# Attention q and k by one f32 transposition and transfers instead of a bf16 transposition for every pair of heads

### What is the reference?

```python
def exterior(p1, p2):
    parts = [p1[..., i] * p2[..., j] - p1[..., j] * p2[..., i] for i, j in _PAIRS]   # 6 pairs
    L = jnp.stack(parts, axis=-1)
    n = jnp.maximum(jnp.linalg.norm(L, axis=-1, keepdims=True), 1e-12)
    return L / n
q1 = (x_bigram @ W1_q).reshape(B, T, H, 4)        # B=8, T=512, H=16; q2, k1, k2 alike
L_q = exterior(q1, q2)
L_k = exterior(k1, k2)
JL_k = L_k @ _J6.T
attn = jnp.einsum('bqhc,bkhc->bhqk', L_q, JL_k) * 6.0 ** (-0.5)
attn = jax.nn.softmax(jnp.where(causal, attn, -jnp.inf), axis=-1)
v = (x @ W_v + b_v).reshape(B, T, H, d_head)
out = jnp.einsum('bhqk,bkhd->bqhd', attn, v).reshape(B, T, D)
return out @ W_o + b_o
```

### What does the change do?

The projections now fill two PSUM banks (7 for q, 5 for k). Lines are scaled and reordered (component before pair), so that one side of one tile of tokens is 96 columns; eight f32 transpositions a sequence bring q and k to PSUM with 96 rows. The split into three bf16 terms is done there, 96 x 512 for each side, and 24 transfers of 48 rows of 1 KB put the terms into their slots of `qkT`; the sync engine issues them (for the first sequence ScalarE issues the twelve of k). Copies of coordinates and of v move from ScalarE to VectorE. The z, the projections, the copies of the coordinates and the first products of sequence 0 move into the feed-forward ahead of attention; z is turned two sequences ahead. Storage is rearranged for that; `lines_a` and `lines_b` are the two parts of `lines`. The loops over sequences are unrolled.

```diff
-SLOT_HEADS = [4 * quad + x for quad in range(HEADS // 4) for x in (0, 2, 1, 3)]
+SLOT_HEADS = [4 * (r // 2) + 2 * half + r % 2 for half in range(2) for r in range(PAIRS)]
+SLOT_PARTS = ((0, 0, 0, 1, 1, 2), (2, 0, 1, 0, 1, 0))
+QK_LOADS = 2 * 2 * SLOTS
+HALF_ROWS = PAIRS * COMPS
 CHUNK_BLOCKS = ([(0, 0), (1, 512), (7, 960)], [(2, 0), (6, 384), (3, 512), (5, 832)], [(4, 0)])
...
+        def load_qk(e, b, side):
+
+            for x in range(3):
+                e.wait_ge(s("part_ready"), 6 * b + 3 * side + x + 1)
+                for slot in range(SLOTS):
+                    if SLOT_PARTS[side][slot] == x:
+                        for half in range(2):
+                            first = ROWS_B * half + COMPS * slot
+                            e.dma_start(qkT[b % 2][first:first + COMPS, :, T * side:T * side + T],
+                                        parts[HALF_ROWS * half:HALF_ROWS * (half + 1), side, x, :]).then_inc(s("qk_loaded"), 16)
...
+            def project(b, q, half, tiles):
+
+                if tiles[0] == 2 * half:
+                    if half == 0:
+                        e.wait_ge(s("turn_bank_free"), nt + b + 3)
+                    if b > 0:
+                        e.wait_ge(s(("q_split", "k_split")[half]), b)
+                rows = bank((7, 5)[half]).rearrange("p (v s i f) -> p v s i f", v=2, s=2, i=2)
+                for i in tiles:
+                    dst = rows[:, :, :, i % 2, :]
+                    e.matmul(dst, zT[q][:, 1 + P * i:1 + P * i + P], w_qk[:, :, :].rearrange("p v (s f) -> p v s f", s=2),
+                             start=True, stop=False, skip_group_check=True)
+                    ins = e.matmul(dst[:, :, 0, :], zT[q][:, P * i:P * i + P], w_qp[:, :, :], start=False, stop=True,
+                                   skip_group_check=True)
+                if tiles[-1] == 2 * half + 1:
+                    ins.then_inc(s("coord_bank"), 1)
...
+            def turn_side(b, side):
+
+                e.wait_ge(s("rows_ready"), b + 1)
+                if side == 0:
+                    e.wait_ge(s("v_copied"), 2 * b + 2)
+                elif inside(b + 1):
+                    e.wait_ge(s("turn_bank_free"), nt + b + 4)
+                for i in range(NT):
+                    n = 2 * (NT * side + i)
+                    ins = e.transpose(bank((7, 5)[side])[0:2 * HALF_ROWS, P * i:P * i + P],
+                                      rows_c[:, n:n + 2, :, :].rearrange("p n c r -> p (n c r)"), ident[:, :])
+                ins.then_inc(s(("q_turned", "k_turned")[side]), 1)
...
-                    def turn_qk(b, q, r):
-
-                        e.wait_ge(s("split"), 2 * b + 2)
-                        if r == 1:
-                            e.wait_ge(s("v_copied"), 2 * b + 2)
-                        elif not (isinstance(b, int) and b == 0 and r == 0):
-
-                            e.wait_ge(s("qk_copied"), PAIRS * b + r - (1 if r in (2, 3, 4) else 0))
-                        for side, src in enumerate((split_q, split_k)):
-                            dst = bank(QK_BANK[r]).bitcast(BF16)[0:QK_ROWS, T * side:T * side + T]
-                            for i in range(NT):
-                                rows = src[:, HEADS * i + 2 * r:HEADS * i + 2 * r + 2, :].rearrange("p h r -> p (h r)")
-                                ins = e.transpose(dst[:, P * i:P * i + P], rows[:, 0:QK_ROWS], ident_b[:, :])
-                        ins.then_inc(s("qk_turned"), 1)
...
+                            if b == 3:
+                                turn_z5(0, 0)
+                            if b == 5:
+                                project(0, 0, 0, (0, 1))
+                                project(0, 0, 1, (2, 3))
...
+                    value_rows(0, 0)
+                    turn_z5(1, 1)
+                    turn_side(0, 0)
+                    turn_side(0, 1)
+                    project(1, 1, 0, (0, 1))
+                    project(1, 1, 1, (2, 3))
+                    stage_gate(e, stage)
+                    e.wait_ge(s("att_bias"), 1)
...
+                        first = b == 0
                         scores(b, q, 0)
-                        turn_qk(b, q, 2)
-                        scores(b, q, 1)
-                        turn_qk(b, q, 3)
                         if not first:
                             weigh(b - 1, 1 - q, 4, 0)
-                        if not last:
-                            turn_z5(b + 1, 1 - q)
-                        scores(b, q, 2)
-                        turn_qk(b, q, 4)
+                        scores(b, q, 1)
                         if not first:
                             weigh(b - 1, 1 - q, 4, 1)
+                        scores(b, q, 2)
+                        if not first:
+                            weigh(b - 1, 1 - q, 5)
+                        if inside(b + 1):
+                            value_rows(b + 1, 1 - q)
                         scores(b, q, 3)
                         if not first:
-                            weigh(b - 1, 1 - q, 5)
-                        if not last:
-                            project(b + 1, 1 - q, 0)
+                            turn_pv(b - 1, 1)
                         scores(b, q, 4)
-                        if not first:
-                            turn_pv(b - 1, 1)
-                        turn_qk(b, q, 5)
-                        if not last:
-                            project(b + 1, 1 - q, 1)
+                        if inside(b + 2):
+                            turn_z5(b + 2, q)
                         scores(b, q, 5)
+                        weigh(b, q, 0, 0)
                         scores(b, q, 6)
+                        if inside(b + 1):
+                            turn_side(b + 1, 0)
+                        weigh(b, q, 0, 1)
+                        scores(b, q, 7)
+                        if inside(b + 1):
+                            turn_side(b + 1, 1)
                         if not first:
                             turn_att(b - 1)
-                        weigh(b, q, 0, 0)
-                        scores(b, q, 7)
-                        if not last:
-                            value_rows(b + 1, 1 - q)
-                        weigh(b, q, 0, 1)
-                        turn_qk(b, q, 6)
                         scores(b, q, 8)
+                        scores(b, q, 9)
                         if not first:
                             out_rows(b - 1)
-                        scores(b, q, 9)
-                        turn_qk(b, q, 7)
                         weigh(b, q, 1, 0)
                         scores(b, q, 10)
                         weigh(b, q, 1, 1)
                         scores(b, q, 11)
+                        if inside(b + 2):
+                            project(b + 2, q, 0, (0,))
+                        scores(b, q, 12)
                         weigh(b, q, 2)
-                        scores(b, q, 12)
+                        if inside(b + 2):
+                            project(b + 2, q, 0, (1,))
                         scores(b, q, 13)
+                        if inside(b + 2):
+                            project(b + 2, q, 1, (2,))
+                        scores(b, q, 14)
+                        if inside(b + 2):
+                            project(b + 2, q, 1, (3,))
+                        weigh(b, q, 3, 0)
+                        scores(b, q, 15)
+                        weigh(b, q, 3, 1)
+                        scores(b, q, 16)
                         turn_pv(b, 0)
-                        scores(b, q, 14)
-                        scores(b, q, 15)
-                        weigh(b, q, 3, 0)
-                        scores(b, q, 16)
-                        weigh(b, q, 3, 1)
-                        if not last:
-                            turn_qk(b + 1, 1 - q, 0)
                         scores(b, q, 17)
-                        if not last:
-                            turn_qk(b + 1, 1 - q, 1)
                     pairs(e, body, fixed=True)
...
+                            if u == 3 and inside(b + 1):
+                                guess_len(b + 1, 1 - q)
+                            if u == 5 and inside(b + 2):
+                                copy_z(b + 2, q)
+                            if u == 8 and b > 0:
                                 copy_att(b - 1)
-                            if not last:
-                                if u == 1:
-                                    copy_z(b + 1, 1 - q)
...
+            def copy_coord(b, half):
+
+                e.wait_ge(s("coord_bank"), 2 * b + half + 1)
+                src = bank((7, 5)[half]).rearrange("p (k g c) -> p k g c", k=4, c=4)
+                dst = coord[:, :, :, :].rearrange("p v (s g) c -> p (v s) g c", s=2)[:, :, 32 * half:32 * half + 32, 0:4]
+                e.tensor_copy(dst, src).then_inc(s("coord_copied"), 1)
...
+            def unit_rows(b):
+
+                e.wait_ge(s("inv_len"), b + 1)
```

(203 more changed lines are left out.)

284 lines of the change are left out of this document (87 added, 197 removed).

### What does the profiler show before the change?

The page is one execution under the profiler, slowest core; times in us unless marked ns, Lnnn a source line. Parts: engine busy times, 40 slices in busy tenths (PEclk is TensorE's granted clock), DMA queues, the critical chain, the costliest instruction groups (busy, mean ns, idle before and its releaser), DMA issues.

```text
span 749.1 us, 17696 instructions
## 1 busy us (share of the span) xinstructions
PE 603.1 (81%) x6668; PEld 409.4 (55%) x6668; DVE 545.9 (73%) x1414; ACT 406.1 (54%) x739; POOL 228.8 (31%) x300
## 2 busy tenths in 40 slices
PE   1889964536898989989898767888777899999775
PEld 1677753424464655646544357677555465565554
DVE  7998947754757658576574577899889677666695
ACT  4598848312777677777775672222276222222474
POOL 7255665120102011021000131677555312111253
PEclk9999995785999999999999977999999999999999
DMA  8401135000000000000000000000000000000012
GB/s 319 94 2 31 32 101 211 0 1 0 2 3 2 2 3 3 2 2 2 3 2 2 1 1 0 1 0 0 2 1 0 0 1 1 0 0 1 0 43 70
DMA packets 26127, 17.64 MB, mean 24 GB/s; under 512 B 18626, under 2 KB 24260, under 8 KB 25668
## 3 DMA queue, kind: packets, MB, share of 16 engines
q1 hardware_dynamic: 26052, 16.61, 7.2%
HBM read 12.41 MB, written 2.10 MB: 19 GB/s over the span
## 4 chain that ended last, share of the span: by engine, by line
PE 36%; DVE 20%; issue 20%; ACT 13%; DVEq 6%; POOLq 2%; POOL 1%; DMA 1%; ACTq 0%
ACT z L385 4%; PE ps L869 4%; PE ps L1071 3%; PE ps L1066 3%; PE ps L816 3%; ACT shared L1137 3%; DVE shared L1731 2%; DVEq L348 2%; PE ps L1057 2%; PE ps L1058 2%; PE ps L848 2%; DVE shared L1736 2%; POOLq L369 1%; PE ps L841 1%; DVE st L347 1%
## 5 line engine op out<-in xcount | busy, mean ns | idle before, releaser
L1232 ACT ACTIVATE shared<-ps 128x1024 f32<-128x1024 f32 x144 | 143.5, 1030 | 55.4 <-PE ps L848 54.2
L366 POOL TENSOR_TENSOR rstd<-arg,minus_half 128x4 f32<-128x4 f32 (+1 forms) x56 | 63.8, 1139 | 219.7 <-DVE arg L354 133.8
L385 ACT ACTIVATE z<-x_tile,shift,rstd 128x128 f32<-128x128 f32 (+1 forms) x192 | 78.3, 483 | 39.6 <-POOL shift L370 39.5
L1624 DVE COPY shared<-ps 100x1024 bf16<-100x1024 bf16 x64 | 44.2, 691 | 55.9 <-PE ps L816 55.9
L869 PE MATMUL ps<-shared 128*32 128x512 f32 (+7 forms) x1024 | 80.0, 421 | 0.0
L816 PE MATMUL ps<-ident_b,shared 128*100 128x128 bf16 x512 | 43.5, 232 | 23.3 <-DVE shared L1620 18.9
L848 PE MATMUL ps<-shared 36*64 36x448 bf16 (+7 forms) x1024 | 56.5, 288 | 0.0
L816 PEld LDWEIGHTS ps<-ident_b,shared 128*100 128x100 bf16 x512 | 34.9, 132 | 35.6 <-DVE shared L1620 20.2
L545 POOL TENSOR_TENSOR shared<-shared 128x128 f32<-128x128 f32 x8 | 3.2, 401 | 164.1 <-ACT shared L1245 164.1
L347 DVE BATCH_NORM_STATS2 st<-x_tile 128x6 f32<-128x128 f32 (+1 forms) x224 | 48.3, 278 | 0.1
L498 POOL TENSOR_TENSOR shared<-shared 128x512 f32<-128x512 f32 x32 | 35.5, 1110 | 41.1 <-ACT shared L1128 41.1
(11 more groups left out here) (192 smaller groups left out, 1426.1 us busy)
## 6 DMA issues: line engine op xcount, KB each, us to landing
shared<-in_zeros SPq DMA_DIRECT2D x2, 2048.0 KB, 10.1
shared<-in_x_blocks SPq DMA_DIRECT2D x4, 512.0 KB, 6.8
x_tile<-in_x SPq DMA_DIRECT2D x1, 2048.0 KB, 11.1
shared<-shared SPq DMA_DIRECT2D x16, 128.0 KB, 2.7
out_x<-x_tile SPq DMA_DIRECT2D x8, 256.0 KB, 2.3
late<-in_dft_f SPq DMA_DIRECT2D x1, 768.0 KB, 4.6
shared<-in_w_lin SPq DMA_DIRECT2D x1, 512.0 KB, 7.4
late<-in_dft_i SPq DMA_DIRECT2D x1, 512.0 KB, 5.3
```

The costliest lines, as they stand in the source:

```text
L366: ins = e.tensor_tensor(rstd[q][:, 0:k, :], arg[q][:, 0:k, :], minus_half[:, 0:k * NT].rearrange("p (k i) -> p k i", k=k), ALU.pow)
L385: ins = e.activation(z[q][:, i, :], x_tile[:, tile(seq(stage, b), i)], ACT.Identity, bias=shift[q][:, i:i + 1], scale=rstd[q][:, 0, i:i + 1])
L1232: e.activation(dst, src, ACT.Exp, scale=SCALE).then_inc(s("p_ready"), 1)
L1624: e.tensor_copy(qkT[q][0:QK_ROWS, r, :], bank(QK_BANK[r]).bitcast(BF16)[0:QK_ROWS, :]).then_inc(s("qk_copied"), 1)
```

### What were the times without the change?

| | before |
|---|---|
| time, median of 3 runs | 753.85 us (750.32 to 754.09) |
| profiled execution: its time / its span | 750.93 us / 749.1 us |
| busy share of the span, PE / DVE / ACT / POOL | 81% / 73% / 54% / 31% |
| mean granted TensorE clock | 0.936 |
| first to last exponential of attention | 177.1 to 421.4 us |
| DMA, mean over the span | 24 GB/s |

### Did it help?

New time over old: 1.048, so slower.

| | before | after |
|---|---|---|
| time, median | 753.97 us | 790.08 us |
| ratio, 95% interval | | 1.048 (1.044 to 1.053) |
| profiled execution: its time / span | 750.93 / 749.1 us | 798.97 / 796.8 us |
| mean granted TensorE clock | 0.936 | 0.883 |
| first exponential of sequence 0 starts / last of sequence 7 ends | 177.1 / 422.4 us | 186.9 / 467.1 us |

The kernel is 36 us slower. The execution profiled after is the slow one of four (798.97 us, the others 786.6 to 791.8), with sequences of 36 to 38 us in the middle; the trace of a fast execution with all transfers too (786.5 us span, the fourth experiment) has sequences of 35 to 37 us and the same two waits of TensorE, 2.0 to 2.5 us for a transfer and 2.5 to 2.8 us before the q turn.

What follows compares the result with a forecast made beforehand. TensorE's queue was taken to bound attention; 2.5 us a sequence, 17 us in all, plus likely 2 us at the first sequence, were to bring 753.9 us to 735 us, between 720 and 754.

Steps and rivals of the forecast that it cites:

- my sum: Preparing the next sequence: seventh score unit, turn and first cast, 24 transfers, landing; next scores free 28.5 us after last start.
- the landing: End of the transfer queue in each sequence: 2.7 us for transfers to land before the next scores are free.
- TensorE's own work: Attention, each sequence: 64 bf16 transpositions (4.6 us) go, eight f32 (1.2 us) come; TensorE's 31 us become about 27.6.
- The issue: 24 transfers in one queue: 0.585 us each, the quickest before; at the median, 0.69 us, 31 us and no gain.
- the low end: Issue cost of the 24 transfers: 0.585 us chosen because rows of 1 KB replace many small pieces.
- The time to the first cast: Within a sequence: seventh score unit about 10.5 us in, then turn and first cast 1.3 us, before the transfers.
- The clock: TensorE in attention: its clock drops, as to 0.56 in the gap before, if it idles at each sequence.
- the worst case: Attention: issues of 0.8 us or more, loads ending 33 us or later, TensorE idling; about 768 us; slower 0.10.
- The first sequence: Before attention: coordinates save some 8 us, feed-forward lengthens about 4, transfers replace 2.7 with 8 to 9; gain 0 to 3, likely 2.
- The rival that bytes were the limit: From the experiments, not the prediction: in attention, the transfers' bytes and not their number cost the time; no chance given.

Runs made afterwards that it cites:

- the fourth experiment: The kernel after, with VectorE's scaling product writing its 768 elements in the order it reads them (output not the reference's); 790.6 us.

### Why was the prediction wrong?

I forecast 735 us (720 to 754) and gave slower a chance of 0.10; the kernel took 790 us. The main cause of the loss is that preparing the next sequence became longer than computing one. The chain from the first scores of a sequence over the length guess, the scaling product, the turn, the first cast to bf16, 24 transfers in one queue and their landing, to the first scores of the next, took 37.0 us; my sum had 28.5, and a sequence took 30.8 us before. 4.5 us of the difference stand ahead of the first transfer and 4.5 us in the queue; the landing gave back 0.5. Two runs show it. With half of the transfers left out from the third sequence on, the kernel took 763.9 us, 26 us less; with ScalarE's length guess made two score units earlier as well, it took 735.4 us.

**TensorE's own work: right.** I said that 64 bf16 transpositions at 4.6 us go, eight f32 ones at 1.2 us come, and that TensorE's pace would be 27.6 us a sequence in place of 31. With half of the transfers and the early guess it was 27.1 us at full clock, and the kernel was 2% faster than the one before. The work did get less; it wasn't what set the pace.

**The issue: mis-sized.** I took 0.585 us, the quickest issue before, and so 14.0 us for 24 transfers. They took 0.72 us, 0.77 us from one to the next, 18.5 us in all. My reason for the low end, that rows of 1 KB are easier than many small pieces, was a guess about what an issue costs; with an eighth of the rows in each transfer an issue still took 0.66 us. The median of the old ones, 0.69 us, would have been close, and by my own sum that already meant 31 us and no gain. The landing was near: 2.2 us, where I had 2.7.

**The time to the first cast: a wait that was left out.** I took 11.8 us from the first scores to the end of the first cast: seven score units at TensorE's pace, 10.5 us, and 1.3 us for turn and cast. It was 16.3 us. TensorE reached the turn after 11.4 us, since it was at half clock for the first 6, then stood 3.0 us, and turn and cast took 1.9 us. The stand was nowhere in my sum: the turn of q (the f32 transpositions) stands in TensorE's queue in order, ahead of the products with v and the later scores, and its operand comes by a chain over three other engines: ScalarE's length guess, placed behind score unit 3, GpSimd's Newton step (2 us), then VectorE's scaling product. The product took 2.5 us, where it took 1 us before the change. That this stand costs the whole gain is shown by two runs: with half of the transfers and no wait for any, a sequence took 31.4 to 32.9 us, no less than before the change; with the guess two score units earlier as well, the stand was 0.15 us and a sequence took 27.1 us, and the kernel 28 us less (763.9 to 735.4).

**The clock: seen, but given only to the worst case.** I tied a fall of the clock to issues of 0.8 us or more. It fell at a stand of some 3 us already: with half of the transfers, after a stand of 3.28 us, the granted clock was 0.50 for 6 us, so 1.2 GHz in place of 2.4, and a group of 16 products with v took 1.94 us in place of 1.07. In the kernel after, it was the same behind the 2.4 us wait for a transfer at the head of a sequence. In the profiled execution this makes TensorE busy for 30.8 us of a sequence with a seventh fewer matmuls. The Trainium skill's "TensorE: Matmul & The Clock Gate", in "HAM oscillation", describes a like case, a loop in which waits for transfers of some 3 to 5 us make each round start at the low clock; the trace agrees, with shorter waits, of 2.0 to 2.6 us. The loop feeds itself: a late transfer slows the very units that the next cast waits for. That fits a run in which a shorter queue helped by more than its length: with each transfer cut to an eighth of its rows (770.9 us) 1.5 us less issuing went with 4 to 6 us less a sequence.

**The first sequence: wrong sign.** I counted 0 to 3 us gained; first scores came at 186.0 in place of 176.2 us, 9.8 us later. The coordinates were ready earlier, but the last step of the feed-forward ended 6 us later (157.7 in place of 151.8 us; I had 4), which ate what they saved: the scaling product began at 166.2 us, before it had been 165.8. From there to the scores the old path took 10.4 us, the new one 19.8: product 2.5, turn and first k cast 4.5 in place of splits and two turns, then 12 issues in 10.3 us on ScalarE's queue and 2.5 us to land, where I had 8 to 9 us for both. With the early preparation undone the scores came at 187.3 us and the kernel took 793.6 us, so it isn't what costs here; by the trace it is mainly the transfers, and no run took them away from the first sequence.

**The rival that bytes were the limit fell.** With the twelve transfers of k on GpSimd's queue, all bytes moved and no middle sequence waited for a transfer: 774.3 us.

The sizes, by medians: the queue 26 us, the stand before the q turn 28 us, the first sequence about 10 us; against them about 26 us gained (an estimate: seven sequences of 27.1 in place of 30.8 us) and a last sequence 2.8 us shorter. That comes to 35 of the 36 us. The two large ones overlap through the clock, and the stand was taken away only together with half of the transfers, so the sum is not exact.

### What carries over to other kernels?

Where each round prepares the next one, add up the loop from a round's first use of its data to the next round's: every cross-engine hop in program order, every issue of the queue, the landing. It must be shorter than the round; a gain on the busiest engine is worth nothing beyond that. Price many small transfers by the issue, at the median that the trace has and not the best, for neither fewer bytes nor longer rows made one much cheaper here. And an in-order wait on TensorE can cost more than its length: here stands of 3.0 to 3.3 us cost 4.3 to 5.8 us a sequence (31.4 to 32.9 against 27.1), since what followed ran at half clock; a cheap instruction on another engine, placed two units earlier, was worth 3.6%.

### What did the runs show of the hardware?

- An issue took 0.72 us on the sync engine for 48 rows of 1 KB, 0.66 us for 6 rows, 0.74 us on ScalarE for 48 rows; on GpSimd's queue, which I had expected to be slower, 0.57 us.
- VectorE's product of 768 f32 elements from two SBUF operands, one of them read at a stride of 24 bytes, took 1.52 us alone and 2.49 us beside GpSimd's addition of 512 elements (1.26 us); with that operand read in order it took 0.96 and 2.00 us. The Trainium skill's "SBUF — State Buffer", in "SBUF: two separate sides", says that a VectorE instruction with two SBUF inputs and a GpSimd instruction that reads SBUF hold a shared pair of ports in turn, each for a whole instruction. The extra 1 us agrees roughly: 1.19 us of the addition lay beside the product.
